# An attention kernel whose four-head block of products is divided into two blocks of two heads

**Profiler page.** The page is one execution under the profiler, slowest core; times in us unless marked ns, Lnnn a source line. Parts: engine busy times, 40 slices in busy tenths (PEclk is TensorE's granted clock), DMA queues, the critical chain, the costliest instruction groups (busy, mean ns, idle before and its releaser), DMA issues.

```text
span 1526.0 us, 24189 instructions
## 1 busy us (share of the span) xinstructions
PE 1372.5 (90%) x8960; PEld 365.1 (24%) x8960; DVE 1323.6 (87%) x1526; ACT 1162.1 (76%) x2219; POOL 187.0 (12%) x172
## 2 busy tenths in 40 slices
PE   2689998999999999899999999899999999999996
PEld 1222222222222222222222222222222222222222
DVE  5899899888899899888899989988898989999980
ACT  2077887787888788677888878777788887888886
POOL 3140022003200002201310002200320000000000
PEclk8599999999999999999999999999999999999999
DMA  6242122223222133122332213232122223221100
GB/s 159 52 94 50 35 64 57 49 52 68 56 46 53 32 67 74 50 45 41 66 74 53 47 42 73 33 73 53 51 65 53 41 45 66 53 50 41 37 1 15
DMA packets 61850, 83.02 MB, mean 54 GB/s; under 512 B 15012, under 2 KB 32932, under 8 KB 61732
## 3 DMA queue, kind: packets, MB, share of 16 engines
q1 hardware_dynamic: 56256, 67.68, 22.2%
q0 software_dynamic: 3792, 12.59, 2.8%
q10 hardware_dynamic: 1684, 1.20, 0.3%
HBM read 66.21 MB, written 14.68 MB: 53 GB/s over the span
## 4 chain that ended last, share of the span: by engine, by line
PE 60%; DVE 29%; ACT 5%; issue 4%; DMA 1%; ACTq 0%; SPq 0%; DVEq 0%
PE psum L744 25%; DVE neg_max L999 23%; PE psum L731 17%; PE psum L711 11%; ACT p_exp L578 4%; PE psum L756 3%; PE psum L635 2%; ACT pv_sb L552 1%; PE psum L640 1%; DVE shift_hi L1012 1%; DVE shift_lo L1022 1%; DVE ctx_all L1015 1%; DVE xn L847 1%; DVE ug L942 1%; PE psum L665 1%
## 5 line engine op out<-in xcount | busy, mean ns | idle before, releaser
L578 ACT ACTIVATE p_exp<-psum 128x512 f32<-128x512 f32 x2048 | 1088.1, 601 | 283.4 <-PE psum L731 273.4
L999 DVE TENSOR_REDUCE neg_max<-psum 128x1 f32<-128x1024 f32 x1024 | 1202.3, 1216 | 109.1 <-PE psum L711 104.0
L731 PE MATMUL psum<-exp_q,exp_k 50*128 50x512 bf16 x2048 | 611.9, 384 | 18.0 <-ACT p_exp L578 12.6
L711 PE MATMUL psum<-max_k,max_q 48*128 48x512 bf16 x2048 | 487.5, 391 | 84.9 <-DVE neg_max L999 44.0
L744 PE MATMUL psum<-p_exp,v_now 128*32 128x512 f32 x4096 | 549.9, 609 | 9.3 <-ACT pv_sb L552 5.5
L731 PEld LDWEIGHTS psum<-exp_q,exp_k 50*128 50x128 bf16 x2048 | 153.4, 94 | 617.4 <-ACT p_exp L578 568.3
L711 PEld LDWEIGHTS psum<-max_k,max_q 48*128 48x128 bf16 x2048 | 111.8, 94 | 277.5 <-DVE neg_max L999 167.6
L744 PEld LDWEIGHTS psum<-p_exp,v_now 128*32 128x32 f32 x4096 | 82.4, 108 | 170.8 <-issue 119.8
L408 POOL COPY v_now<-v_all 128x256 f32<-128x256 f32 x32 | 12.8, 401 | 564.5 <-PE psum L744 557.9
L1007 DVE RECIPROCAL sum_inv<-psum 128x16 f32<-128x16 f32 x64 | 16.5, 258 | 57.0 <-PE psum L756 57.0
L420 POOL CAST part_hi<-full 128x1024 bf16<-128x1024 f32 x14 | 14.6, 1041 | 302.9 <-ACT full L518 302.9
(11 more groups left out here) (100 smaller groups left out, 380.3 us busy)
## 6 DMA issues: line engine op xcount, KB each, us to landing
max_q<-q_parts SPq DMA_DIRECT2D x64, 192.0 KB
max_q<-q_parts SPq DMA_DIRECT2D x64, 128.0 KB
max_k<-k_parts SPq DMA_DIRECT2D x64, 96.0 KB
exp_q<-q_parts SPq DMA_DIRECT2D x64, 96.0 KB
exp_k<-k_parts SPq DMA_DIRECT2D x64, 96.0 KB
max_q<-q_parts SPq DMA_DIRECT2D x64, 64.0 KB
max_k<-k_parts SPq DMA_DIRECT2D x64, 64.0 KB
exp_q<-q_parts SPq DMA_DIRECT2D x64, 64.0 KB
```

What stands on the lines that cost most here:

```text
L578: nc.scalar.activation(p_exp[:, s % 2, j, :], score_bank(kt, j), ACT.Exp, scale=SCALE).then_inc(exp_done, 1)
L711: mm = nc.tensor.matmul(dst[:, c * HQ:(c + 1) * HQ], max_q[64 * c:64 * c + KR, mg % 2, 2 * p + h, q0:q0 + 128], max_k[64 * c:64 * c + KR, ...
L731: nc.tensor.matmul(score_bank(kt, j), exp_k[at:at + KX, g % 2, p, kt * 128:(kt + 1) * 128], exp_q[at:at + KX, g % 2, p, half * HQ:(half + ...
L999: nc.vector.tensor_reduce(neg_max[:, mu % 2, col:col + 1], slot(max_slot(s % T, h)), AX.X, ALU.max, negate=True).then_inc(ring_free, 1)
```

**Timings so far.**

| | before |
|---|---|
| median of 3 runs | 1529.45 us (1527.97 to 1531.69) |
| the profiled execution: its own time, its span | 1527.79 us, 1526.0 us |
| PE (TensorE matmul) busy | 1372.5 us, 90% |
| DVE (VectorE) busy | 1323.6 us, 87% |
| ACT (ScalarE) busy | 1162.1 us, 76% |
| L744 products, busy and mean of one record | 549.9 us, 609 ns, x4096 |
| L731 scores, busy and mean | 611.9 us, 384 ns, x2048 |
| L711 maxima, busy and mean | 487.5 us, 391 ns, x2048 |
| mean granted TensorE clock | 0.975 |

**Computes.**

```python
# branch 1, for each of B = 4 rows of S = 1024 tokens
scores = jnp.einsum('bsnd,btnd->bnst', q4, k4) * scale
probs = jax.nn.softmax(scores, axis=-1)
a_dot = jnp.einsum('bnst,btnd->bsnd', probs, v4)
out = (a_dot * (1.0 - w) + a_mem * w).reshape(B, S, D_MODEL)
...
# branch 2, with weights mixed from the two chosen experts of 8
attn = jax.nn.softmax(jnp.einsum('bhsd,bhtd->bhst', q, k), axis=-1)
ctx = jnp.einsum('bhst,bhtd->bhsd', attn, v)
```

**Modification.**

`pv(q)` becomes `pv(q, p)`, which makes the products of two heads, 2p and 2p + 1. In a step the order maxima 0, scores 0 and 1, maxima 1, scores 2, products of four heads, scores 3 becomes maxima 0, scores 0 and 1, products of heads 0 and 1, maxima 1, scores 2 and 3, products of heads 2 and 3. Each block waits for the exponentials of its own two heads alone, and the semaphore of the products is raised behind the second block.

```diff
-            def pv(q):
+            def pv(q, p):
+
                 u, t = q // T, q % T
-                pe.wait_ge(exp_done, J * (q + 1))
-                if t == 0:
+                pe.wait_ge(exp_done, J * q + 2 * p + 2)
+                if t == 0 and p == 0:
                     if u >= 1:
                         pe.wait_ge(pv_evac, u)
                     if u % 2 == 0:
                         pe.wait_ge(v_staged, u // 2 + 1)
-                for j in range(J):
+                for j in (2 * p, 2 * p + 1):
                     last = nc.tensor.matmul(pv_bank[32 * j:32 * j + 32, :], v_now[:, (u // 2) % 2, t, j, :],
                                             p_exp[:, q % 2, j, :], start=(t == 0), stop=(t == T - 1))
-                last.then_inc(pv_done, 1)
+                if p == 1:
+                    last.then_inc(pv_done, 1)
...
+                if has_pv(s):
+                    pv(s - 1, 0)
                 if has_max(s):
                     maxima(s, 1)
                 if has_scores(s):
                     scores(s, 2)
+                    scores(s, 3)
                 if has_pv(s):
-                    pv(s - 1)
-                if has_scores(s):
-                    scores(s, 3)
+                    pv(s - 1, 1)
```

**Effect.** New time over old: 1.1718, so slower.

| | before | after |
|---|---|---|
| median | 1528.71 us (4 runs, 1527.87 to 1531.69) | 1792.16 us (4 runs, 1791.22 to 1792.31) |
| ratio to before | | 1.1718, 95% interval 1.1698 to 1.1738 |
| span of the profiled execution | 1526.0 us | 1789.4 us |
| PE busy | 1372.5 us, 90% | 1710.9 us, 96% |
| DVE busy | 1323.6 us, 87% | 1367.2 us, 76% |

The kernel became slower by 263 us. The medians of before differ a little from those ahead of the prediction, because one more run of that kernel stands beside the new one. The clock is no part of the difference: it was granted slightly more fully after the change.

What follows compares the result with a forecast made beforehand. TensorE was to bound each step at 3.06 us, the others staying at 2.43; 0.66 us more in 512 steps, 338 us, gives 1867 us, less about 35 us of waits: 1830 us, range 1770 to 1895 us.

Steps and rivals of the forecast that it cites:

- The other way that the prediction weighed: In the products: stream feed limits passes, two heads take half the time, kernel ends at 1515 us; chance of faster 0.03.
- Which block lengths were forecast: In the products: a pass lasts as long for one head as for four, so two heads still take 0.99 us.
- The sum for a step: TensorE's own work per step goes from 1.97 to 3.06 us; 0.66 us more in 512 steps, 338 us.
- That pairing scores 2 and 3 is worth nothing: In the scores: score 3 already overlaps the first maxima; eight half-height matmuls remain four slots of 0.22 us, no gain.
- The term that was too small: At the change of units: waits partly vanish behind a longer TensorE, taking about 35 us from the forecast.
- the two places that the prediction named: Waits at the change of units, for the copy of the product bank and for the turned maxima; together about 35 us.

**Why the prediction was right, and which of its terms was too small.**

**The main cause.** The change makes TensorE run two float32 blocks of products in each step where it ran one, and a block lasts as long with two heads as with four. That adds a block of 0.98 us to each of 512 steps; TensorE had been waiting for part of this time, and the rest lengthens an ordinary step by 0.645 us, 330 us in all; waits that became shorter in other steps gave 68 us back. A block of four records (two heads) takes 0.98 us, one of eight records (four heads) 0.99 us. The heads lie in four column strips of the array that work at the same time; with two heads, two of them have nothing to do. When all four heads were computed in both blocks, twice the products, the kernel took 1805.61 us, only 13 us more than the changed kernel's 1792.16. When the two blocks of two heads followed each other directly, with nothing between them, they ran as one block of 1.00 us and the kernel took 1530.19 us, as before the change (1.0005, interval 0.9996 to 1.0015). So what costs is that other matmuls stand between two halves which would otherwise share the array. The other way that the prediction weighed, that a block of two heads takes half of the time and the kernel gains, is ruled out by the same block lengths.

The Trainium skill bears on this in "TensorEngine Tiling (Array Packing)", section "Key Properties": tiles operate independently and can execute matmuls in parallel, while changing the tiling mode drains the engine. The trace agrees with the first: two or four records are open at once. On the second it shows only that the first slot after a block takes 0.32 us instead of 0.22; no run here separates a drain from the mere end of the products.

**Which block lengths were forecast.** That a block of two heads would still take 0.99 us was read from four records open at once and from a whole-width float32 product with records of like length. It was right: 0.98 us. The forecast said the same of a block of one head, which no run tried.

**The sum for a step.** TensorE's own work was forecast to go from 1.97 to 3.06 us, 0.99 for the second block and 0.10 for a second slot of 0.32 us, all on the path because ScalarE and VectorE need only about 2.43. Measured were 3.045 us, with no other engine on the chain in these steps. With the step of before at 2.40 us, 0.645 us in 512 steps are 330 us, 8 less than the forecast 338. This takes all 512 steps for ordinary ones. Fewer than half are (233 and 244 of 511 intervals lie within 0.03 us of 2.39 and 3.04); the others hold a turn, a copy or a preparation on top, and what changed in those is told below, under the term that was too small. Note that the products' busy time grew by 528 us, twice the loss: in the old step TensorE's own work left 0.43 us over, which the first part of the added work filled for nothing.

**That pairing scores 2 and 3 is worth nothing.** This holds only as a comparison of the old step with the new one: both have four slots of half-height matmuls. It would be wrong as a rule. In the old order score 3 already shared its slot with the maxima behind the products. Outside the ordinary steps the new place of score 3 gave about 0.27 us in a unit, 17 us in all, which is shown below with the preparations. Once the blocks are apart, the halves have to come out even: with score 3 behind the second block the kernel took 1949.23 us, 157 us more than with the pair, and its step 3.25 instead of 3.045 us. About 105 of the 157 us are the longer ordinary step; the others are waits at the copy of the product bank and at preparations. The pairing therefore saves something once the blocks are apart. In the kernel before, with its single block, putting score 3 ahead of the products costs: that kernel took 1584.53 us, since score 3 then waits for the step's first exponential.

**The term that was too small** is the 35 us for waits that vanish behind a longer TensorE; no sum stood behind it. Its size can be read from the traces. The copies of the product bank run from 109.1 to 1516.5 us before and from 114.9 to 1780.0 after, which is 22.34 and 26.43 us for each unit of eight steps. Less eight ordinary steps (19.20 and 24.36 us), 3.14 us of other time were left in a unit before and 2.07 after: 1.07 us less, 68 us in 64 units. That 1529 + 330 - 68 = 1791 us comes out near the measured time is no further proof, since the 68 us are what the ordinary steps leave over.

One of the two places that the prediction named for this was wrong. Where the products wait for the copy of their bank, the stretch before was only 0.18 us over an ordinary one, and it is 0.20 over after, so nothing was won there (averaged over units 2 to 60, 0.35 and 0.30). Where heads and maxima are turned, something was. The chain before (start, us, what), the bank's copy first and then the turn:

```profile
1019.42 1.00 PE psum L744 x8
...
1022.00 1.06 PE psum L744 x8
...
1026.86 0.99 PE psum L744 x8
...
1028.17 0.60 PE psum L756 x4
...
1029.38 0.21 DVE shift_lo L1022
...
1030.31 0.99 PE psum L744 x8
```

From 1019.42 to 1022.00 are 2.58 us, against 2.40. The block before the turn began at 1026.86 and the one behind it at 1030.31: 3.45 us, 1.05 more than a step, of which VectorE's work on the turned rows holds a part. The same places after the change:

```profile
1211.86 0.98 PE psum L745 x4
...
1213.58 1.05 PE psum L745 x4
...
1221.26 0.98 PE psum L745 x4
1222.24 0.59 PE psum L758 x4
1222.83 0.11 PE psum L762
...
1223.48 0.98 PE psum L745 x4
```

From one block to the next is half a step now, 1.52 us in ordinary steps. Here it is 1.72 us for the copy, and 2.22 for the turn, so the turn adds 0.70 us instead of 1.05: VectorE takes the turned rows while TensorE runs a block of products, and only the transposes themselves are paid. That is 0.35 us of the 1.07 in a unit.

Most of the rest is in a place that the prediction didn't name, the steps that hold a preparation. Behind score 1 the preparation waits for the last exponential of the step before. In the kernel before this one is late, because its score stands behind the products:

```profile
1031.66 0.61 ACT p_exp L578
...
1032.31 1.16 PE psum L640 x8
```

In the changed kernel score 3 stands ahead of the second block, the exponential is done in time, and the preparation follows the scores at once:

```profile
1226.31 0.22 PE psum L731 x2
1226.53 1.05 PE psum L635 x2
```

Averaged over units 2 to 60 (from the start of one block of products to the next, ordinary 2.39 us before and 3.04 after), the place in a unit where this preparation stands was 1.04 us above an ordinary one before and is 0.77 above it after: 0.27 us in a unit. That is the work of the new place of score 3 and not of the division: with score 3 put back behind the second block it was 1.02 again. The step that can hold the other kind of preparation, behind the products, and the one after it were 0.82 us above two ordinary ones before and are 0.47 after: 0.35 us in a unit. These are in part waits for VectorE, whose maxima were 23% of the chain of before and are 5% of that of after; TensorE's idle time that they ended before its own maxima (L711) fell from 44.0 to 18.4 us in the run. The remaining 0.1 us of a unit lies in other steps.

**Where the difference came from.** 1830 us were forecast and 1792 measured; the difference of 38 us is the 8 us of the step and 33 us of this term, less 3 us of rounding in the forecast and of what the measured terms leave open. Both terms missed to the same side, so no error hid another; but that the 35 us were even half of the true size rests in part on luck, since one of the two places named for them gave nothing and the preparations were not thought of.

**What to carry to other kernels.**

Here float32 products that share the array by column strips were paid by the pass and not by the head, with two strips filled or four: before dividing such a block, count the blocks that will have other work between them, since each costs its whole length even with half of its strips empty. Splitting the call was free while the parts stayed adjacent and the second wait was already met. Compare the engine's own work in a step with that of its partners: added work is free up to the waiting that it fills, and only the rest is multiplied by the number of steps. Then look at the steps that hold other work: a matmul moved ahead of a long block lets the engine behind it start earlier, and waits there can vanish.

**What the runs showed of the hardware beyond the forecast.**

- A separate wait between two parts of a block didn't keep them from running as one. Score 2 ahead of it waits for all exponentials of the step before, so the wait was always met when TensorE came to it, and the eight records took 1.00 us. What a wait that is not yet met would do was not run.
- With all four heads computed in both blocks, the price of two more float32 heads in a block that runs anyway was 13 ns (1805.61 against 1792.16 us, 1024 blocks).
- With score 3 put back behind the second block, the place of one bfloat16 matmul of half height was worth about 105 us in the pace of the steps: the eight half-height matmuls then fall into groups of five and three instead of four and four, and one more slot of about 0.21 us is paid in a step, 512 times.
